# Half of a VectorE refining step moved to GpSimd in the mode loop of a language-model tower

### What does this kernel compute?

```python
# capacity routing: softmax over all 8192 tokens, the top 1024 tokens of each of 8 experts
probs = softmax(x_flat @ Wr, axis=0)
vals, idx = top_k(probs.T, 1024)
# state-space kernel: sums over N = 64 modes at each frequency
rec = 1.0 / (g[:, :, None] - Lam[:, None, :])
cau = lambda v: einsum('hn,hln->hl', v, rec)
k00, k01, k10, k11 = (cau(a * b) for a in (conj(C), conj(P)) for b in (B, P))
```

### What was edited?

For the second mode of each pair the first refining step goes to GpSimd, as two instructions: an addition into a new buffer, which waits for the square, and a product, which waits for the guess. VectorE does the first mode alone, then the test of the bisection, then waits for GpSimd's product, then the second step for the pair. The separate `take` step of the bisection goes; its bit is folded into the last step of the decision.

```diff
--- before.py
+++ after.py
@@ -1315,7 +1315,7 @@
         one = lambda n, dt=F32: m.sb(n, [P, 1], dt)
         mx, mxb, rsum, inv, cnt, clt, ceq, lim, off1 = (one(n) for n in "mx mxb rsum inv cnt clt ceq lim off1".split())
         mx8, mxr = m.sb("mx8", [1, EXPERTS]), m.sb("mxr", [1, P // EXPERTS, EXPERTS])
-        cand, bit, take = one("cand", I32), one("bit", I32), one("take", I32)
+        cand, bit = one("cand", I32), one("bit", I32)
         ROUNDS = 32
         bits = m.sb("bits", [P, ROUNDS + 2], I32)
         pl, pa, pt, pc = m.ps(), m.ps(), m.ps(), m.ps()
@@ -1326,7 +1326,8 @@
         s_cnt, s_mask, s_cand, s_dve3 = m.sem("cnt"), m.sem("mask"), m.sem("cand"), m.sem("dve3")
         s_guess, s_R = two("guess"), two("R")
         s_S, s_Sc = ([m.sem(f"{n}{u}") for u in range(4)] for n in ("S", "Sc"))
-        s_act2, s_dve5 = m.sem("act2"), m.sem("dve5")
+        s_act2, s_dve5, s_den, s_odd = m.sem("act2"), m.sem("dve5"), m.sem("den"), two("odd")
+        den = [m.sb(f"den{v}", [P, HALF]) for v in range(2)]
         rows_v = rows.rearrange("(n p) c -> p n c", p=P)
         TT, TS, STT = nc.vector.tensor_tensor, nc.vector.tensor_scalar, nc.vector.scalar_tensor_tensor
         ITERS = MODES // 4
@@ -1415,6 +1416,17 @@
                     st.close()
                 keep_sums(ITERS - 1)
 
+            @block.gpsimd
+            def _(pool):
+                for i in passes(pool, ITERS):
+                    for v in range(2):
+                        u = 2 * v + 1
+                        pool.wait_ge(s_act2, 4 * i + 2 * v + 1)
+                        nc.gpsimd.tensor_tensor(den[v][:, :], sqr[u], q2[:, bass.ds(i * 4 + u, 1)].broadcast_to([P, HALF]), ALU.add).then_inc(s_den, 1)
+                        pool.wait_ge(s_den, 2 * i + v + 1)
+                        pool.wait_ge(s_guess[v], i + 1)
+                        nc.gpsimd.tensor_tensor(sqr[u], den[v][:, :], guess[u], ALU.mult).then_inc(s_odd[v], 1)
+
             @block.vector
             def _(dve):
                 st = Steps(dve, s_dve)
@@ -1438,12 +1450,11 @@
                 def test(r):
                     nc.vector.tensor_scalar(junk[:, :], below[:, :], cand[:, :].bitcast(F32), None, ALU.is_lt, ALU.add,
                                             accum_out=cnt[:, :]).then_inc(s_cnt, 1)
-                    nc.vector.tensor_tensor(take[:, :], cand[:, :], bits[:, bass.ds(r + 1, 1)], ALU.bitwise_or)
 
                 def decide(s2, r):
                     dve.wait_ge(s_mask, r + 1)
                     s2.link(STT(out=bit[:, :], in0=pc[:, 0:1], scalar=float(CAP), in1=bits[:, bass.ds(r, 1)], op0=ALU.is_ge, op1=ALU.mult))
-                    s2.link(TT(cand[:, :], take[:, :], bit[:, :], ALU.bitwise_xor))
+                    s2.link(STT(out=cand[:, :], in0=bit[:, :], scalar=bits[:, bass.ds(r + 1, 1)], in1=cand[:, :], op0=ALU.bitwise_xor, op1=ALU.bitwise_xor))
 
                 share()
                 for i in passes(dve, ITERS):
@@ -1451,11 +1462,12 @@
                     for v in range(2):
                         pair = (2 * v, 2 * v + 1)
                         r = 2 * i + v
+                        u = 2 * v
+                        dve.wait_ge(s_guess[v], i + 1)
+                        ins = STT(out=sqr[u], in0=sqr[u], scalar=q2[:, bass.ds(i * 4 + u, 1)], in1=guess[u], op0=ALU.add, op1=ALU.mult)
                         test(r)
-                        dve.wait_ge(s_guess[v], i + 1)
-                        for u in pair:
-                            ins = STT(out=sqr[u], in0=sqr[u], scalar=q2[:, bass.ds(i * 4 + u, 1)], in1=guess[u], op0=ALU.add, op1=ALU.mult)
                         s5.link(ins)
+                        dve.wait_ge(s_odd[v], i + 1)
                         STT(out=R2[v], in0=sqr2[v], scalar=-2.0, in1=guess2[v], op0=ALU.add, op1=ALU.mult).then_inc(s_R[v], 1)
                         if v:
                             for u in (0, 1):
```

### What does the profiler show before the change?

One profiled execution on the slowest core, in us unless ns is written; L12 is line 12 of the kernel. 1 busy time (PEld: TensorE's weight loads), 2 busy tenths in 40 slices (PEclk: granted clock), 3 DMA queues, 4 the chain that ended last, 5 costly groups with the idle time before them and its releaser, 6 DMA issues. The chain is left out here.

```text
span 1521.4 us, 26014 instructions
## 1 busy us (share of the span) xinstructions
PE 1285.7 (85%) x9497; PEld 1007.7 (66%) x9497; DVE 1007.2 (66%) x2242; ACT 653.1 (43%) x1207; POOL 379.3 (25%) x267
## 2 busy tenths in 40 slices
PE   7748999999899869997399968999852999995998
PEld 5536777777677747772299966777652888883554
DVE  2727778877787743445799985878127498776554
ACT  3546756666665424432499912232200100112444
POOL 0012322331331200000000018888750243220111
PEclk7969999999999969998555557989985999997999
DMA  4000000000000001114100012334644000000111
GB/s 145 1 16 1 2 2 0 0 0 0 0 0 0 1 15 29 34 39 125 11 0 0 0 34 58 52 68 71 168 81 139 1 1 0 0 0 8 31 32 42
DMA packets 60138, 45.86 MB, mean 30 GB/s; under 512 B 13655, under 2 KB 54570, under 8 KB 59050
## 3 DMA queue, kind: packets, MB, share of 16 engines
q1 hardware_dynamic: 48356, 36.33, 7.9%
q0 software_dynamic: 11264, 8.66, 4.0%
q10 hardware_dynamic: 454, 0.01, 0.0%
HBM read 27.94 MB, written 17.04 MB: 30 GB/s over the span
## 5 line engine op out<-in xcount | busy, mean ns | idle before, releaser
L1574 POOL DMA_INDIRECT ex_sel<-rows,moe_lists x64 | 73.8, 1153 | 421.4 <-DVE moe_lists L1609 402.5
L1362 PE MATMUL banks<-moe_W,all_LM 128*128 (+1 forms) x512 | 117.2, 424 | 13.2 <-DVE all_LM L1459 13.2
L1362 PEld LDWEIGHTS banks<-moe_W,all_LM 128*128 128x128 f32 x512 | 112.3, 332 | 14.6 <-issue 10.8
L1501 POOL DMA_INDIRECT acc<-moe_y,moe_lists x64 | 107.4, 1678 | 23.9 <-issue 19.1
L2420 PE MATMUL banks<-sc_YF,sc_inv 128*128 128x256 f32 x448 | 99.7, 384 | 5.6 <-ACT all_HX L2448 5.6
L2448 ACT COPY all_HX<-banks 128x512 f32<-128x512 f32 x32 | 17.9, 591 | 198.4 <-DVE all_stats L2530 105.1
L2420 PEld LDWEIGHTS banks<-sc_YF,sc_inv 128*128 128x128 f32 x448 | 86.1, 193 | 18.6 <-issue 6.7
L669 ACT COPY at_pm<-banks 32x128 f32<-32x128 f32 (+1 forms) x192 | 56.5, 294 | 81.5 <-PE banks L837 79.7
L1019 DVE TENSOR_TENSOR at_pm<-banks,at_see 128x768 f32<-128x768 f32 x64 | 58.2, 951 | 41.7 <-PE banks L837 41.7
L837 PE MATMUL banks<-at_qc,at_kc 32*128 32x128 f32 x1280 | 78.6, 292 | 8.5 <-DVE at_pm L1019 2.6
L837 PEld LDWEIGHTS banks<-at_qc,at_kc 32*128 32x128 f32 x1280 | 63.3, 187 | 30.5 <-DVE at_pm L1019 14.3
(11 more groups left out here) (512 smaller groups left out, 3162.4 us busy)
## 6 DMA issues: line engine op xcount, KB each, us to landing
tok_tok<-in_x SPq DMA_DIRECT2D x4, 1024.0 KB, 8.9
acc<-all_HX SPq DMA_DIRECT2D x16, 256.0 KB, 2.3
rows<-rl_xn SPq DMA_DIRECT2D x16, 256.0 KB, 2.4
ex_W<-in_L_ffn_W SPq DMA_DIRECT2D x16, 256.0 KB
out<-ff_yo SPq DMA_DIRECT2D x16, 256.0 KB, 2.2
all_LM<-in_c_fwd SPq DMA_DIRECT2D x1, 2816.0 KB, 15.4
sc_inv<-in_c_inv SPq DMA_DIRECT2D x1, 2816.0 KB, 9.2
ex_sel<-rows,moe_lists POOLq DMA_INDIRECT x64
```

The costliest lines, as they stand in the source:

```text
L1362: ins = nc.tensor.matmul(ps[u][:, q, :], R[u][:, P * q:P * q + P], W2[:, i * 4 + u, :, :].rearrange("p a b -> p (a b)"), start=True, stop= ...
L1501: nc.gpsimd.indirect_dma_start(acc, bass.IndirectOffsetOnAxis(ap=lists[:, e, c:c + 1], axis=0), y[e % 2][:, c, :], None, compute_op=ALU.ad ...
L1574: nc.gpsimd.indirect_dma_start(sel[e % 2][:, c, :], None, rows, bass.IndirectOffsetOnAxis(ap=lists[:, e, c:c + 1], axis=0)).then_inc(s_gat ...
```

### What were the times without the change?

| | before |
|---|---|
| median of 3 runs | 1525.53 us |
| profiled execution | 1523.16 us, span 1521.4 us |
| VectorE busy, whole span | 1007.2 us (66%) |
| ScalarE busy, whole span | 653.1 us (43%) |
| GpSimd busy, whole span | 379.3 us (25%) |
| 800 to 820 us, in the loop: TensorE, VectorE, ScalarE, GpSimd busy | 18.74, 18.35, 18.67, 0.00 us |
| granted TensorE clock in that stretch | 0.50 (1.2 GHz) |

### What was predicted before the run?

VectorE, taking turns with GpSimd at the memory, was to bound the loop: 6.9 us own work + 2.2 standing = 9.1 us a pass, 0.65 more than before, 16 x 0.65 = 10.4 us over the loop. Predicted 1535.5 us, 1522 to 1546.

### Faster or slower?

New time over old: 1.0068, so slower.

The kernel after takes 1535.9 us (median of 5 runs, 1533.93 to 1540.66), the kernel before 1525.91 us in the same runs: a ratio of 1.0068, 95% interval 1.0044 to 1.0091. It became about 10 us slower. The profiled execution after took 1535.32 us with a span of 1533.6 us, 12.2 us more than before. Of these, 9.9 us lie in the loop: from the first square to the last decision it took 138.5 us before (746.49 to 884.94) and 148.4 us after (748.41 to 896.77). Another 1.9 us lie ahead of it, in code that the change leaves alone; there the start of the loop moved between 746.5 and 753.9 us from one profiled execution to another.

A forecast was written before the change was run, and what follows sets the result against it.

The forecast's parts named there:

- slower by more than half a per cent: Outcome for the whole kernel's time, given a chance of 0.53.
- the one within half a per cent: Outcome that the whole kernel's time stays within half a per cent of before, given a chance of 0.40.
- VectorE sets the pace before: In the loop before, VectorE sets the 8.47 us pass, with no wait but 0.41 us at its turn.
- ScalarE would hold it near 8.18 us: In the loop, even with VectorE free, ScalarE would hold the pass at 8.47 - 0.29 = 8.18 us.
- the forecast 4.6: Most the loop could gain if VectorE became free: 16 x 0.29 = 4.6 us.
- the two engines would take turns: In the loop, GpSimd's 4.2 us and VectorE's 3.8 us on two tiles come one after the other: 8.0 us.
- VectorE would have some 6.9 us of its own left: VectorE's own work in a loop pass, after about 1.5 us is taken off it.
- half of the time of two: Each of two first steps taken off VectorE in a pass counted 0.70 us, half of 1.40 us.
- a plain gain of near 0.1 us: Take steps removed from VectorE in a loop pass, counted as near 0.1 us off its work.
- VectorE would stand 2 to 2.5 us in a pass: VectorE's standing in a loop pass while GpSimd holds the memory, about 2 to 2.5 us; 2.2 in the sum.
- the forecast's 1.04 us: Time of each of GpSimd's four 128 x 512 instructions in a loop pass, 4.2 us together.
- the standing would fall on the large steps on two tiles: VectorE's remaining steps on two tiles, 2 x (0.70 + 1.22) = 3.8 us a pass, would alternate with GpSimd.

### Why the prediction came out

The forecast was 1535.5 us and the measured time 1535.9 us (ratio 1.0068, interval 1.0044 to 1.0091). The mechanism was right; two terms of its sum were off, in opposite directions. Of the outcomes that the forecast gave chances to, slower by more than half a per cent fits best, but the interval reaches down to 0.44 per cent and doesn't rule out the one within half a per cent.

The main cause: GpSimd's two new instructions per pair read tiles from SBUF, and while one of them runs, a VectorE instruction that reads two SBUF operands stands, even one of a single element: 1.76 us in a pass of 9.04 us. With GpSimd's work at the same place but on data that nobody needs, and VectorE doing all the steps, the loop pass took 10.44 us against 8.61 us without GpSimd, and the kernel 1558.88 us. With the kernel after left as it is, but GpSimd's instructions cut to 32 of 512 columns (the others are left without their first step), the pass took 8.07 us instead of 9.04. With GpSimd filling a tile instead of reading one, VectorE lost nothing (8.61 us).

The parts of the change add up per pass: the new order and the folded bit +0.14 us (8.47 to 8.61), the first steps taken off VectorE -0.54 us (to 8.07, where ScalarE becomes the limit), GpSimd's hold on the memory +0.97 us (to 9.04). That is +0.57 us, or 16 x 0.57 = 9.1 us, against 9.9 us measured in the loop; the first two passes grew by more than the others, by 0.95 and 0.74 us.

Point by point:
- That VectorE sets the pace before, and that ScalarE would hold it near 8.18 us: right. With the narrow GpSimd instructions ScalarE's squares had no wait left and the pass took 8.07 us, a little less than forecast. So the most that a relief of VectorE could gain was 6.4 us and not the forecast 4.6.
- That the two engines would take turns, read from the attention stage's GpSimd product and VectorE product that ran one after the other: right. In the pass after, each of four VectorE steps ends only once GpSimd's instruction is done.
- That VectorE would have some 6.9 us of its own left: mis-sized. After, a pass of 9.04 us less 1.76 us of standing leaves 7.28 us. Three slips make the 0.4 us. The subtraction itself gives 6.97 us (8.47 less 1.5). A first step by itself takes 0.75 us, not half of the time of two, so the two that went saved 2 x (1.41 - 0.75) = 1.32 us and not 1.40. And the largest: the removed take step was counted as a plain gain of near 0.1 us, while with VectorE alone the new order and the folded bit made the pass 0.14 us longer. From the start of a decision to VectorE's next instruction it grew from 0.38 to 0.65 us; how much of that is the fold's and how much the order's stays open.
- That VectorE would stand 2 to 2.5 us in a pass: mis-sized, 1.76 us. GpSimd's work was even longer than assumed, 2 x (1.04 + 1.27) = 4.6 us and not 4.2, as the product of two full tiles takes 1.27 us; the forecast's 1.04 us came from a product whose operands are broadcast. Yet more of it fell beside VectorE's test, its copies from PSUM and the turn of the pass, where VectorE starts nothing for 0.5 us.
- That the standing would fall on the large steps on two tiles: only partly. The largest share, 0.73 + 0.26 = 0.99 of 1.76 us, fell on the last step of the decision, which handles a single element per partition and which the forecast did not count among the steps that take turns.

The sum came out at 9.1 us against 9.04 because 0.4 us too little own work met 0.4 us too much standing. That the total came so close is luck; its terms were each 0.4 us off.

### What carries over to other kernels?

Before moving work from VectorE to GpSimd, add GpSimd's instructions that read SBUF to VectorE's instructions with two SBUF operands: here they ran one after the other, and only the rest (one-operand tests, copies from PSUM, idle time) lay beside GpSimd. GpSimd took 4.6 us a pass to relieve VectorE of 1.3 us, which did not pay; with ScalarE 0.4 us behind as the next limit, even GpSimd instructions of next to no length brought only 0.4 us a pass. Where an instruction's duration varies, and above all where a one-element instruction takes a microsecond, look at what the other engine was doing: that time is filed under busy, not under waits.

### What did the runs show of the hardware?

- A one-element VectorE step (128 x 1, two SBUF operands and a scalar read from SBUF) waits for the end of a GpSimd instruction that reads: 0.22 us undisturbed, up to 0.95 us beside a product. The reverse holds too: a one-column GpSimd addition took 0.73 us beside VectorE's 1.22 us step, and 0.19 us undisturbed.
- A VectorE step that was held doesn't take its whole time again when GpSimd is done. It ended 1.08 us behind GpSimd's instruction where it takes 1.22 us alone (128 x 1024), 0.55 us where it takes 0.75 (128 x 512) and 0.01 us where it takes 0.22 (128 x 1), so 0.14 to 0.21 us of each lay beside GpSimd.
- GpSimd fills of 128 x 1024 (0.95 us each) left VectorE's steps at 1.22 us: of the GpSimd instructions run here, only those that read collided with them.
- A GpSimd product of two full tiles took 1.27 us for 512 columns and 0.25 us for 32, an addition with one broadcast column 1.04 and 0.24 us. So from 32 to 512 columns the product costs 1.02 us and the addition 0.80 us. The Trainium skill, in "GPSIMD Engine Reference", section "Elementwise — side-by-side cycle accounting", gives about 2.6 cycles per element for two operands; by that and its 1.2 GHz, 480 columns would be an estimated 1.04 us. The product agrees, the addition with a broadcast operand is faster.
- Folding a small step into another one brought nothing here: with one instruction fewer for a bit, a decision took 0.51 us from its start to the end of its last step, where it had taken 0.35 us. The folded step itself takes 0.22 us where the one before took 0.16.
